# More chunks of a gather fetched row by row, and edge inputs moved two pairs at a time, in a two-layer graph network

**Profile.** The page is one execution under the profiler, slowest core; times in us unless marked ns, Lnnn a source line. Parts: engine busy times, 40 slices in busy tenths (PEclk is TensorE's granted clock), DMA queues, the critical chain, the costliest instruction groups (busy, mean ns, idle before and its releaser), DMA issues.

```text
span 2005.2 us, 42268 instructions
## 1 busy us (share of the span) xinstructions
PE 1651.5 (82%) x10118; PEld 1227.6 (61%) x10118; DVE 1400.4 (70%) x3184; ACT 646.6 (32%) x981; POOL 1465.8 (73%) x1577
## 2 busy tenths in 40 slices
PE   4778777888788878788878888788888998889897
PEld 4666565666556656566645666566666666666666
DVE  4696555756566667666757767777777787877797
ACT  3554444444444444444351111121121121211221
POOL 5777777777777777777737777777777777777774
PEclk8787878878888888988879889999888888988898
DMA  7333332333333333323412222222222222222232
GB/s 196 106 81 83 83 82 82 82 82 82 87 83 82 82 82 81 83 81 83 123 40 57 59 59 59 59 59 59 58 59 59 58 59 59 59 58 59 57 100 56
DMA packets 106271, 151.22 MB, mean 75 GB/s; under 512 B 37308, under 2 KB 66406, under 8 KB 105918
## 3 DMA queue, kind: packets, MB, share of 16 engines
q0 software_dynamic: 49568, 100.88, 20.0%
q1 hardware_dynamic: 52784, 44.68, 7.6%
q10 hardware_dynamic: 3664, 2.87, 0.5%
HBM read 135.07 MB, written 13.21 MB: 74 GB/s over the span
## 4 chain that ended last, share of the span: by engine, by line
POOL 51%; issue 21%; SPq 17%; PE 5%; DVE 2%; DMA 2%; ACT 1%; ACTq 0%; DVEq 0%
POOL sent L565 51%; SPq L469 9%; SPq L465 7%; PE bank L991 1%; DMA sent<-up_table,senders 1%; SPq L686 1%; PE bank L1046 1%; PE bank L1052 0%; DMA radial_embedding<-basis 0%; DMA x_sb<-in_x 0%; PE bank L1064 0%; PE bank L1166 0%; PE bank L975 0%; PE bank L1080 0%; DMA basis<-near_lengths 0%
## 5 line engine op out<-in xcount | busy, mean ns | idle before, releaser
L565 POOL DMA_INDIRECT sent<-up_table,senders x765 | 721.8, 944 | 262.9 <-issue 229.7
L565 POOL DMA_INDIRECT sent<-h_table,senders x769 | 726.0, 944 | 255.8 <-issue 233.4
L991 PEld LDWEIGHTS bank<-onehot,msg 128*128 128x128 f32 x4692 | 635.3, 215 | 243.3 <-DVE msg L1420 126.3
L991 PE MATMUL bank<-onehot,msg 128*128 128x128 f32 x4692 | 714.5, 309 | 76.3 <-DVE msg L1420 76.1
L975 PE MATMUL bank<-Wf_sb,hid 128*128 128x128 f32 x1568 | 261.1, 319 | 170.7 <-DVE msg L1385 168.9
L975 PEld LDWEIGHTS bank<-Wf_sb,hid 128*128 128x128 f32 x1568 | 228.6, 224 | 196.8 <-DVE msg L1385 193.6
L1385 DVE TENSOR_TENSOR msg<-bank,sent 128x512 f32<-128x512 f32 x196 | 135.4, 691 | 291.5 <-issue 244.9
L1335 DVE TENSOR_TENSOR onehot<-relT,bank 128x512 f32<-128x512 f32 x392 | 265.7, 678 | 8.2 <-PE bank L991 7.9
L1401 DVE TENSOR_TENSOR dots<-sent,bank 128x384 f32<-128x384 f32 x196 | 108.6, 554 | 151.1 <-DMA sent<-up_table,senders 144.3
L796 ACT ACTIVATE soft<-soft 128x512 f32<-128x512 f32 x196 | 122.1, 623 | 219.3 <-DVE soft L1355 178.0
L1348 DVE TENSOR_TENSOR sums<-sums,bank 128x128 f32 (+1 forms) x392 | 135.6, 346 | 77.8 <-PE bank L991 71.2
(11 more groups left out here) (145 smaller groups left out, 1480.6 us busy)
## 6 DMA issues: line engine op xcount, KB each, us to landing
basis<-in_edge_weight SPq DMA_DIRECT2D x196, 100.0 KB
by_rows_sp<-up_table SPq DMA_DIRECT2D x1152, 0.5 KB
by_rows_sp<-h_table SPq DMA_DIRECT2D x1024, 0.5 KB
by_rows_act<-up_table ACTq DMA_DIRECT2D x1024, 0.5 KB
sent<-h_table,senders POOLq DMA_INDIRECT x769
sent<-up_table,senders POOLq DMA_INDIRECT x765
by_rows_act<-h_table ACTq DMA_DIRECT2D x640, 0.5 KB
basis<-near_lengths SPq DMA_DIRECT2D x196, 16.0 KB
```

The costliest lines, as they stand in the source:

```text
L565: pool.indirect_dma_start(sent[:, n % SLOTS, j, :], None, table, bass.IndirectOffsetOnAxis(pick, 0))\
L991: last = t_.matmul(ps[:, k, :], msg[:, p, j, k * P:(k + 1) * P], onehot[:, p, j, :], start=(j == 0), stop=(j == some - 1))
```

**Starting point.**

- median of 3 runs: 2009.88 us (2007.66 to 2010.02)
- the profiled execution's own time: 2007.64 us
- its span in the profile: 2005.2 us
- PE busy: 1651.5 us (82%)
- DVE busy: 1400.4 us (70%)
- ACT busy: 646.6 us (32%)
- POOL busy: 1465.8 us (73%)
- granted TensorE clock, mean: 0.868 of full speed

**Computes.**

```python
def _L0_gnn_ref(...):
    h = features @ W_lin.T
    basis = gaussian_smearing(edge_distances)             # 50 centers
    ef = shifted_softplus(basis @ Wf1 + bf1) @ Wf2 + bf2
    messages = h[senders] * ef
    agg = jax.ops.segment_sum(messages, receivers, num_segments=N_NODES)
    return shifted_softplus(agg @ Wm1 + bm1) @ Wm2 + bm2

def _L1_gnn_ref(...):
    Y1 = SQ3 * edge_vec / (norm(edge_vec) + 1e-12)
    emb = _radial_embedding(edge_length)                  # 8 values an edge
    h = jax.nn.silu(emb @ mlp_w0 + mlp_b0)
    h = jax.nn.silu(h @ mlp_w1 + mlp_b1)
    w = (h @ mlp_w2 + mlp_b2).reshape(-1, 4, MUL)
    ss, vv = xs[senders], xv[senders]                     # linear maps of the node features
    m0 = w[:, 0] * ss
    m1 = w[:, 1][:, :, None] * ss[:, :, None] * Y1[:, None, :]
    m2 = w[:, 2][:, :, None] * vv
    m3 = w[:, 3] * (jnp.einsum('emc,ec->em', vv, Y1) / SQ3)
    ... # segment_sum over receivers, two output matrices, / 16

x = _layernorm(x + _L0_gnn_ref(x, edge_weight, ..., src, dst))
x = _layernorm(x + _L1_gnn_ref(x, edge_attr_3, edge_weight, src, dst, ...))
```

**Patch.** It makes 43 chunks by rows: 18 in layer 0 (12 by SyncE, 6 by ScalarE) and 25 in layer 1 (14 and 11). The sender numbers are multiplied by 512 once, on VectorE, so that the row's DMA takes the loaded value as its byte address; the values for a pair of halves are loaded by one instruction, not one for each seven. `basis` has four slots of a half pair each in place of two, and one DMA moves two pairs; the embedding of layer 1 is loaded the same way, into the same tile. TensorE's `filter1` of the first pair waits for the sums of all units. The diff, cut to its core (`Rows` takes layer, engine, chunk, start, halves between two chunks, rows a pair):

```diff
     assert 7 < len(early)
     width = tiles * P + P
     all_windows = width // WINDOW
-    row_halves = [Rows(0, "sp", 3, 16, 22, 12, halves),
-                  Rows(0, "act", 2, 16, 32, 8, halves),
-                  Rows(1, "sp", 3, 16, 18, 15, halves),
-                  Rows(1, "act", 2, 16, 20, 13, halves)]
+    row_halves = [Rows(0, "sp", 3, 16, 14, 19, halves),
+                  Rows(0, "act", 2, 16, 26, 10, halves),
+                  Rows(1, "sp", 3, 16, 12, 22, halves),
+                  Rows(1, "act", 2, 16, 16, 16, halves)]
...
 
     sent = sb("sent", [P, SLOTS, HALF_CHUNKS, P])
     by_rows = {e: sb(f"by_rows_{e}", [P, 2, P]) for e in sorted({r.engine for r in row_halves})}
-    basis = sb("basis", [P, 2, HALF])
+    basis = sb("basis", [P, 4, HALF])
...
     onehot = sb("onehot", [P, 2, HALF_CHUNKS, WINDOW])
-    emb_in = sb("emb_in", [2 * BESSEL, 2, HALF])
+    emb_in = basis[0:2 * BESSEL]
     h1 = sb("h1", [P, 2, HALF])
...
 
-    def fetch_rows(eng, engine_type, r, table, some, k):
+    def load_places(engine_type, r, some, k):
 
         if len(some) == 0:
-            return
-        if some[0] == 0:
-            wait(eng, s_placed[r], k - 1)
+            return []
         pair, column = r.place(k)
-        for first in range(some[0], some[-1] + 1, 7):
-            now = range(first, min(first + 7, some[-1] + 1))
-            _, numbers_now = nc.values_load_multi_w_load_instructions(
-                src_i[pair:pair + 1, column + now[0]:column + now[-1] + 1],
-                engines=[engine_type], min_val=0, max_val=nodes - 1, skip_runtime_bounds_check_because="senders are nodes")
-            for i, number in zip(now, numbers_now):
-                eng.dma_start(by_rows[r.engine][i:i + 1, k % 2, :], table[bass.ds(number, 1), :])\
-                    .then_inc(d_by_rows[r][k % 2], 16)
+        _, places = nc.values_load_multi_w_load_instructions(
+            src_i[pair:pair + 1, column + some[0]:column + some[-1] + 1],
+            engines=[engine_type], min_val=0, max_val=(nodes - 1) * ROW_BYTES,
+            skip_runtime_bounds_check_because="senders are nodes")
+        return list(zip(some, places))
+
+    def fetch_rows(eng, r, table, rows_at, k):
+
+        flat = table.bitcast(U8).rearrange("(a n) c -> a (n c)", a=1)
+        for i, place in rows_at:
+            if i == 0:
+                wait(eng, s_placed[r], k - 1)
+            eng.dma_start(by_rows[r.engine][i:i + 1, k % 2, :].bitcast(U8),
+                          flat[:, bass.ds(place, ROW_BYTES)]).then_inc(d_by_rows[r][k % 2], 16)
...
             sp.dma_start(bias3[part:part + 1, :, :], bparts[:, part, :])\
                 .then_inc(d_bparts, 16)
 
-        wt_halves = edge_weight.rearrange("(n e) -> n e", e=HALF)
+        wt_fours = edge_weight.rearrange("(m a s e) -> m s a e", a=2, s=2, e=HALF)
+        near_fours = near_dram.rearrange("(m a s) e -> m s a e", a=2, s=2)
+        emb_fours = emb_dram.rearrange("(m a) (s k) e -> m s k a e", a=2, s=2)
...
                 if r.engine == "sp":
                     k, some = r.of_pair(n)
                     if n == r.start:
-                        sp.wait_ge(d_rows[0], 16)
+                        sp.wait_ge(s_places, 1)
                         if layer == 0:
                             for s in range(WIDE):
                                 sp.wait_ge(table0["stored"][s], stores_of(s))
                         else:
                             sp.wait_ge(s_table, 16 * len(units))
-                    fetch_rows(sp, mybir.EngineType.SP, r, table, some, k)
+                    fetch_rows(sp, r, table,
+                               load_places(mybir.EngineType.SP, r, some, k), k)
...
-        def move_basis(h):
-            if h.parity:
+        def load_basis(m):
+
+            if m >= iterations:
                 return
-            g = h.pair_slot
-            b = h.before(2)
-            pair_b = b.pair()
-            read, stored = h.upto(3), h.uses(32, 1)
-            if h.real():
-                wait(sp, d_emb[g], stored)
-                wait(sp, L0["filt1"], read)
-                for s in range(2):
-                    first = s * SPREAD
-                    sp.dma_start(basis[first:first + RADIAL, g, :],
-                                 wt_halves[at(h.number(1, s), 1), :].broadcast_to([RADIAL, HALF]))\
-                        .then_inc(L0["r_in"][g], 16)
-                    sp.dma_start(basis[first + RADIAL:first + ROWS, g, :],
-                                 near_dram[at(h.number(1, s), 1), :].broadcast_to([BESSEL, HALF]))\
-                        .then_inc(L0["r_in"][g], 16)
-            if b.real():
-                g = b.pair_slot
-                wait(sp, L0["basis"], b.pair_upto())
-                for s in range(2):
-                    sp.dma_start(emb_dram[at(pair_b, 1), s * BESSEL:(s + 1) * BESSEL, :]
-                                 .rearrange("a k e -> (a k) e"),
-                                 basis[s * SPREAD + RADIAL:s * SPREAD + ROWS, g, :])\
-                        .then_inc(d_emb[g], 16)
-            if h.rel == 6:
-                load_layer1_weights()
-            if h.real():
-                own_rows(0, h.rel, h_dram)
+            q, slots = m % 2, slice(m % 2 * 2, m % 2 * 2 + 2)
+            wait(sp, d_emb[q], m // 2 * 32)
+            wait(sp, L0["filt1"], (m - 1) * SLOTS)
+            for s in range(2):
+                first = s * SPREAD
+                sp.dma_start(basis[first:first + RADIAL, slots, :],
+                             wt_fours[m, s].rearrange("(o a) e -> o a e", o=1)
+                             .broadcast_to([RADIAL, 2, HALF])).then_inc(L0["r_in"][q], 16)
+                sp.dma_start(basis[first + RADIAL:first + ROWS, slots, :],
+                             near_fours[m, s].rearrange("(o a) e -> o a e", o=1)
+                             .broadcast_to([BESSEL, 2, HALF])).then_inc(L0["r_in"][q], 16)
+
+        def store_embedding(m):
+
+            q, slots = m % 2, slice(m % 2 * 2, m % 2 * 2 + 2)
+            sp.wait_ge(L0["basis"], 2 * (m + 1))
+            for s in range(2):
+                sp.dma_start(emb_fours[m, s],
+                             basis[s * SPREAD + RADIAL:s * SPREAD + ROWS, slots, :])\
+                    .then_inc(d_emb[q], 16)
+
         sp.wait_ge(s_const, 8)
         sp.wait_ge(d_near, 16)
-        all_halves(iterations, move_basis, 2)
-
-        def load_embedding(h):
-            if h.parity:
+        load_basis(0)
+        load_basis(1)
+        for m in range(iterations):
+            store_embedding(m)
+            own_rows(0, m * SLOTS, h_dram)
+            load_basis(m + 2)
+            if m == 1:
+                load_layer1_weights()
+            own_rows(0, m * SLOTS + 2, h_dram)
+
+        def load_embedding(m):
+
+            if m >= iterations:
                 return
-            g = h.pair_slot
-            wait(sp, L1["filt1"], h.pair_upto(2))
-            sp.dma_start(emb_in[:, g, :],
-                         emb_dram[at(h.pair(), 1), :, :].rearrange("a k e -> (a k) e"))\
-                .then_inc(L1["r_in"][g], 16)
+            q, slots = m % 2, slice(m % 2 * 2, m % 2 * 2 + 2)
+            wait(sp, L1["filt1"], 2 * (m - 1))
+            sp.dma_start(emb_in[:, slots, :],
+                         emb_dram[2 * m:2 * m + 2].rearrange("a k e -> k a e"))\
+                .then_inc(L1["r_in"][q], 16)
 
         def store_units(some, ready, table, rows_of_unit, sem):
             for u in some:
...
-        for s in range(2):
-            sp.wait_ge(d_emb[s], 32 * iterations)
-        for n in range(SLOTS):
-            load_embedding(Half(n, halves))
+        for q in range(2):
+            sp.wait_ge(d_emb[q], 32 * ((iterations + 1 - q) // 2))
+        sp.wait_ge(L0["filt1"], halves)
+        load_embedding(0)
+        load_embedding(1)
         store_units(units, s_rows, v_dram, table_rows, s_table)
-        for n in range(SLOTS, halves):
-            load_embedding(Half(n, halves))
-            if n % 2 == 0:
-                own_rows(1, n, v_dram)
+        for m in range(iterations):
+            own_rows(1, m * SLOTS, v_dram)
+            load_embedding(m + 2)
+            own_rows(1, m * SLOTS + 2, v_dram)
         store_units(units, s_done, out, out_rows, s_out)
         sp.wait_ge(s_out, 16 * len(units))
 
...
         def make_basis(h):
 
 
-            g = h.pair_slot
             used = slice(0, SPREAD + ROWS)
-            rows = basis[used, g, :]
-            wait(act, L0["r_in"][g], h.uses(64))
+            rows = basis[used, h.in_four, :]
+            wait(act, L0["r_in"][h.four], h.four_uses(64))
...
 
+        held = {}
+
         def own_rows(layer, h, table):
 
             for r in rows_of_layer(layer):
                 if r.engine == "act" and h.real():
                     k, rows = r.of_pair(h.rel - h.parity)
                     if h.rel == r.start:
-                        act.wait_ge(d_rows[0], 16)
```

(53 more changed lines are left out.)

**Outcome.** Run time went up by 4.6%.

| | before | after |
|---|---|---|
| median | 2009.95 us (2007.66 to 2014.91, 4 runs) | 2101.24 us (2097.7 to 2102.47, 4 runs) |
| span of the profiled execution | 2005.2 us | 2100.7 us |
| first to last gather, layer 0 | 962.2 us, 769 gathers | 1018.9 us, 764 gathers |
| first to last gather, layer 1 | 955.6 us, 765 gathers | 986.7 us, 757 gathers |
| loads of numbers on SyncE's queue | 410, 509.1 us in all | 168, 563.8 us in all |

The ratio is 1.0465, with a 95% interval of 1.0447 to 1.0483: the change made the kernel slower. The 13 gathers are gone, and both layers are longer all the same. (The times of gathers and the sums of loads are added up from the trace.)

What follows compares the result with a forecast made beforehand. GpSimd's gathers were taken to set the pace in both layers, with SyncE's queue just keeping up. From 2009.9 us, less 16.2 for 13 gathers, plus 1.5 of stalls, came 1995 us, range 1987 to 2040 us.

Steps and rivals of the forecast that it cites:

- other issues: SyncE's queue: three a pair instead of six in layer 0, 1.0 us; half a one instead of one in layer 1, 0.2 us.
- GpSimd's gathers set the pace in both layers before: GpSimd, both layers: gathers at 1.25 us each set the pace; 13 fewer, five and eight by layer, save 16.2 us.
- SyncE's queue is nearly full: SyncE's queue takes the moved cost; before, a pair of halves took 9.93 us against 10.0 us for eight gathers.
- A row costs 0.28 to 0.34 us without the multiplication: SyncE's queue: a row falls from 0.41 us to 0.28 to 0.34 us; rows sum to 5.3 and 6.2 us a pair.
- A load costs 0.14 us a value: SyncE's queue: one load a pair, 3.0 us for 19 rows in layer 0, 3.5 us for 22 in layer 1.
- It just fits: SyncE's queue needs 9.3 us a pair in layer 0 and 9.9 us in layer 1, against 10.0 us for eight gathers.
- The way to the other side: Rows at 0.34 us or loads at 0.2 us a value: SyncE needs 10.5 to 11.5 us a pair; slower, chance 0.28.
- TensorE has room: TensorE, late layer 1: busy 178 of 200 us, enough for a 1% faster pace, perhaps a microsecond or two of stalls.

**Why the prediction was wrong.**

The kernel became 91 us slower because SyncE's queue needs 10.7 us for a pair of halves in layer 0 and 10.6 us in layer 1, more than the 9.7 and 9.6 us that GpSimd needs for the gathers left in a pair (7.8 and 7.7 in the mean, 1.25 us each). What makes the queue too slow is the loads of row addresses that begin off a multiple of four values: those of 19 and 22 values take 4.1 to 5.0 us, where loads of as many values that begin at a multiple of four take 1.9 us. With those loads alone made to begin and end at multiples of four, and every row, DMA and basis move kept, the kernel took 1989.5 us, against 2007.4 us for the kernel before on that chip. With each of these loads begun one value earlier it took 2397 us.

The terms of a pair on SyncE's queue, in us. The measured ones are added up from the traces over the stretch in which rows are fetched, each from its start to the start of what follows on the queue, and rounded one by one:

| | layer 0: before | forecast | after | layer 1: before | forecast | after |
|---|---|---|---|---|---|---|
| rows | 5.0 | 5.3 | 6.1 | 6.1 | 6.2 | 7.1 |
| loads of numbers | 2.6 | 3.0 | 3.5 | 3.6 | 3.5 | 3.3 |
| other issues | 2.2 | 1.0 | 1.1 | 0.4 | 0.2 | 0.2 |
| idle | 0.0 | | 0.0 | 0.0 | | 0.1 |
| sum | 9.8 | 9.3 | 10.7 | 10.1 | 9.9 | 10.6 |

Against before, the rows grew by 1.1 and 1.0 us a pair; the loads grew by 0.9 us in layer 0 and fell by 0.4 us in layer 1, where many of the kernel before begin off a multiple of four as well. So the added rows filled the queue too, and the starts of the loads are what could be taken back.

Step by step:

- **GpSimd's gathers set the pace in both layers before, 1.25 us each; taking 13 away is worth 16.2 us.** The price was right, but it is collected only where SyncE keeps up. In the kernel as changed GpSimd waited 110 us for free slots, and nothing of the gain was left. With the loads aligned, layer 0 was 6.7 us and layer 1 was 9.7 us shorter from first to last gather than before, 16.4 us together, and the whole kernel 17.9 us faster. Against the changed kernel with the row counts of before (2003.9 us), it was 14.4 us faster. "In both layers" was not quite so: SyncE's queue was already 17% of the chain that ended last, nearly all of it between about 1480 and 1890 us, late in layer 1. The page of before says:

```profile
POOL 51%; issue 21%; SPq 17%; PE 5%; DVE 2%; DMA 2%; ACT 1%; ACTq 0%; DVEq 0%
```

- **SyncE's queue is nearly full, so the cost moves there.** Right: SyncE's queue is now 70% of the chain.
- **A row costs 0.28 to 0.34 us without the multiplication; the sum takes 0.28 us.** This is the step that failed. The measured price lies within these bounds, but the sum took the low one. A row came 0.32 us after the one before it in the median and took 0.33 us in all, the longer first one of a group included. So the rows of a pair took 6.1 us, not 5.3 us, and 7.1 us, not 6.2 us. That is the largest miss in both layers. With rows at 0.28 us the queue would have needed about 9.8 and 9.6 us a pair, near GpSimd's pace (an estimate: 18.3 and 21.3 rows a pair at 0.28 us, the other terms as measured).
- **A load costs 0.14 us a value: 3.0 us for 19, 3.5 us for 22.** As a mean this came near, 3.5 us in layer 0 and 3.3 us in layer 1, but by luck, for the price was wrong. The estimate laid a line through the shortest load (0.45 us) and the median of all (1.29 us), as though size alone made the difference. In the changed kernel 19 values took 1.9 us at two of seven starts and 4.3 us at four, and 22 values 1.9 us at three of six and 4.8 us at two. What the prediction had no term for is where a load begins, and that decided whether the change pays: aligned, a load took 1.6 us in the mean of layer 0 and 1.7 us in layer 1, and the queue needed 8.8 and 8.9 us a pair.
- **It just fits.** It did not. The sums of 9.3 and 9.9 us had the row at the favourable end of what the rows of the trace allowed. And the 10.0 us they were held against counted eight gathers a pair, while 7.8 are left in layer 0 and 7.7 in layer 1, which take 9.7 and 9.6 us: in layer 1 the forecast of 9.9 us did not fit even so.
- **The way to the other side is priced at about 2060 us.** Its row at 0.34 us is nearly what happened. But its own sum, 168 pairs at 10.5 us or more against 10.0 us, is at least 84 us, so about 2094 us or more. The time was 2101 us.
- **TensorE has room.** Right: with the loads aligned it was busy 177 of 200 us in late layer 1, at a granted clock of 0.92, and GpSimd issued 161 gathers there, one more than before.

The other parts of the change are not to blame. With the 30 chunks of before, but byte addresses, one load a pair and four slots, the kernel took 2003.9 us, and TensorE waited 8 us for the basis. The 215 us that TensorE waited for it in the changed kernel followed from SyncE being late: with the loads aligned it waited 10 us.

The spread was visible in the trace of the kernel before, too. In its chain (start, us):

```profile
1503.81 1.81 SPq L465
...
1514.60 1.23 SPq L465
```

Both loads bring seven values. The first begins at value 97 of its chunk, the second at 112, a multiple of four. And in layer 0 five values took 1.37 us in the median, where seven took 1.22 us. Loads of one size with two durations were a sign that the size was not the whole price.

**What to carry to other kernels.**

When work moves to a sequencer that is already near the pace, add up its pair or iteration with each term at the unfavourable end of its rows, and hold it against the work that the other engine has left; a sum that fits only with the favourable ends is a forecast of the other side. When one kind of instruction has durations that its size doesn't order, find what does before scaling it up. Let loads of many values into registers begin and end at a multiple of four 4-byte values, even if that brings some that are not used: it took this kernel from 2101 to 1989.5 us.

**What the runs showed of the hardware.**

- A load of 4-byte values from SBUF into the registers of SyncE's or ScalarE's queue (TENSOR_LOAD) that begins off a multiple of four values took 1.37 us for 5, 2.4 us for 10, 3.2 us for 14, 4.3 us for 19 and 4.8 us for 22 (medians): about 0.20 us for each further value. With 19 values it made no difference whether the load began one, two or three values past a multiple of four. The Trainium skill, "Runtime: NRT & Kernel Launch", section "Instruction fetch mechanics", gives about 200 ns a register for TENSOR_LOAD even in bulk, for loads that the page describes as coming from HBM; the durations here, from SBUF, are near it.
- Begun at a multiple of four they took far less: 0.49 us for 4, 0.74 us for 8, 1.2 us for 16, 1.5 us for 20, 1.7 us for 24. That is about 0.24 us for each four values, 0.06 us a value. Against the Trainium skill's 0.2 us a register the measurement decides here. Values beyond the last whole four cost about 0.2 us each again: 19 took 1.9 us, 20 took 1.5 us. That four values travel together is my reading of these durations; only the durations are shown.
- One value took 0.45 to 0.70 us in the trace of before, 0.54 us in the median, and four took 0.49 us. The Trainium skill, "DMA: Bandwidth & Descriptors", section "Latency and other measured facts", puts the floor of a `tensor_load` at about 600 ns; here the measurement decides.
- Without the register operation that scaled the row's number (37 ns by itself), a row's DMA came 0.32 us after the one before it, not 0.41 us: more was saved than the operation's own time.
